# Sum of messages: rows of groups 6 to 10 fetched into the array that x is later loaded into

### Which function is being tuned?

```python
def _gat_forward(x, edge_index, W_e, W_r, a):
    src, dst = edge_index
    h_e = jnp.einsum('nf,hfd->hnd', x, W_e)
    h_r = jnp.einsum('nf,hfd->hnd', x, W_r)
    ...  # score of each edge from h_r[src], h_r[dst]; leaky_relu; softmax over the edges of a source
    att = ex / (denom + EPS)
    msg = att[:, :, None] * jnp.transpose(h_e[:, dst], (1, 0, 2))
    out = jax.ops.segment_sum(msg, src, num_segments=N)
    return out.reshape(N, HEADS * D)

x = x + _gat_forward(_layernorm(x), edge_index, W_e, W_r, a)
x = x + ffn(_layernorm(x))
```

### What does the change do?

The rows of groups 6 to 10 no longer go to the buffers that groups 0 to 4 leave; they go to `x_sb` (`spare`), which is five groups' rows long. They are asked for as soon as VectorE has made the first step of the carry between strips (`carry_ask`), without a wait for a weighed tile. From group 11 on the six buffers are used in turn again: group 11 takes group 0's, and so on. The semaphores of a row buffer are shared with the spare places, so a second fetch under one semaphore waits for the first to land. The memory clear of x's last block moves from group 1 to group 11; the loads of x stay where they were, one block per group from group 6 on.

```diff
--- before.py
+++ after.py
@@ -724,7 +724,7 @@
         early_out = [sem(f"early_out{j}") for j in range(RING)]
         ask, rows_up, cols_down = sem("carry_ask"), sem("carry_rows"), sem("carry_cols")
         shift_done, exped, att_turned, att_kept = sem("max_subtracted"), sem("exped"), sem("att_turned"), sem("att_kept")
-        k.update(att_turned=att_turned, att_kept=att_kept)
+        k.update(att_turned=att_turned, att_kept=att_kept, carry_ask=ask)
         order = ORDER
         use = lambda n, t: GT * n + t + min(max(n - PICK_AT + 1, 0), TG + 1)
 
@@ -774,6 +774,8 @@
                 for t in range(GT - 1):
                     pool.indirect_dma_start(k["msg_rows"][:, n, t * F:(t + 1) * F], None, he_d,
                                             bass.IndirectOffsetOnAxis(ap=k["target"][:, q + t:q + t + 1], axis=0)).then_inc(k["msg_rows_in"][n], 16)
+            for j in range(FLAT):
+                pool.wait_ge(early_out[j], 16 * len(range(j, G, RING)))
 
         def on_vector(dve):
             link = k["dve_chain"].on(dve)
@@ -1079,8 +1081,28 @@
         logit, kept = sem("logit_parts_done"), sem("logit_parts_kept")
         first_tile = message_tile
         loaded = k["msg_row_loaded"]
-        rows_landed = lambda n: 16 * (GT - 1) * (n // ROWS + 1)
-        row_loaded = lambda n: 16 * (n // ROWS + 1)
+        spare = x_sb[:, :, :].rearrange("p (r t) (c h d) -> p r t c h d", t=GT, c=CH, h=2)
+        SPARE = NB // GT
+        FIXED = ROWS + SPARE
+
+        def home(n):
+            if n < ROWS:
+                return n
+            return n - ROWS if n < FIXED else (n - SPARE) % ROWS
+
+        def times_used(n):
+            if n < FIXED:
+                return 1 + n // ROWS
+            return 1 + (n - SPARE) // ROWS + (home(n) < SPARE)
+
+        def place(n):
+            return spare[:, home(n)] if ROWS <= n < FIXED else g[:, home(n)]
+
+        def lodger(n):
+            return n - FIXED if n < FIXED + ROWS else n - ROWS
+
+        rows_landed = lambda n: 16 * (GT - 1) * times_used(n)
+        row_loaded = lambda n: 16 * times_used(n)
         slot_of = lambda o: (o + 1) % SLOTS
         block_at = lambda i: NB - 1 - i
         FIRST = NB - SLOTS
@@ -1105,15 +1127,24 @@
                     sp.wait_ge(freed, turn[t])
                     sp.nop().then_inc(opened, 1)
 
-            sp.wait_ge(ends_counted, 1)
+            def load_row(n):
+                lo = first_tile(n) // GT * P
+                sp.dma_start(place(n)[:, GT - 1, :, :, :].rearrange("p c h d -> p (c h d)"),
+                             early_d[lo:lo + P, :]).then_inc(loaded[home(n)], 16)
+
+            sp.wait_ge(k["carry_ask"], 1)
+            for n in range(ROWS, FIXED):
+                sp.wait_ge(loaded[home(n)], row_loaded(home(n)))
+                load_row(n)
             for done in range(G):
                 open_group(done)
-                n = done + ROWS
-                if n >= G:
-                    continue
-                r, lo = n % ROWS, first_tile(n) // GT * P
-                sp.dma_start(g[:, r, GT - 1, :, :, :].rearrange("p c h d -> p (c h d)"), early_d[lo:lo + P, :]).then_inc(loaded[r], 16)
-                b = n - 2 * AHEAD
+                if done < ROWS:
+                    if done < SPARE:
+                        sp.wait_ge(loaded[done], row_loaded(ROWS + done))
+                    load_row(done + FIXED)
+                elif FIXED <= done < G - ROWS:
+                    load_row(done + ROWS)
+                b = done - ROWS
                 if 0 <= b < NB:
                     if b == NB - 1:
                         sp.wait_ge(clear, 1)
@@ -1139,11 +1170,17 @@
                 pool.affine_select(out=sum_parts[:, :], in_=sum_parts[:, :], compare_op=ALU.not_equal, fill=1.0,
                                    base=-32 * c, pattern=[[-1, 32]], channel_multiplier=1).then_inc(gate_made, 1)
                 pool.wait_ge(gate_made, c + 3)
-            for n in range(AHEAD, G):
-                r, q = n % ROWS, first_tile(n)
+            pool.wait_ge(k["carry_ask"], 1)
+            for n in range(ROWS, G):
+                r, q = home(n), first_tile(n)
+                if n < FIXED:
+                    pool.wait_ge(got[r], rows_landed(r))
+                elif n < FIXED + ROWS and r < SPARE:
+                    pool.wait_ge(got[r], rows_landed(ROWS + r))
                 for t in range(GT - 2, -1, -1):
-                    pool.wait_ge(made, GT * (n - ROWS) + GT - t)
-                    pool.indirect_dma_start(g[:, r, t, :, :, :].rearrange("p c h d -> p (c h d)"), None, he_d,
+                    if n >= FIXED:
+                        pool.wait_ge(made, GT * lodger(n) + GT - t)
+                    pool.indirect_dma_start(place(n)[:, t, :, :, :].rearrange("p c h d -> p (c h d)"), None, he_d,
                                             bass.IndirectOffsetOnAxis(ap=k["target"][:, q + t:q + t + 1], axis=0)).then_inc(got[r], 16)
             pool.wait_ge(rden_ready, 1)
             for b in range(NB):
@@ -1223,7 +1260,7 @@
                 weight = att[:, tg * GT + t, :, strip, :]
                 if 0 < GT * n + GT - 1 - t < GT * (AHEAD + 2):
                     dve.wait_ge(made, GT * n + GT - 1 - t)
-                dve.tensor_tensor(msgs[:, r, t, :, :, 0:D], g[:, n % ROWS, t, :, :, :], bcast(weight, 3, D),
+                dve.tensor_tensor(msgs[:, r, t, :, :, 0:D], place(n)[:, t, :, :, :], bcast(weight, 3, D),
                                   ALU.mult).then_inc(made, 1)
 
             for n in range(G):
@@ -1236,11 +1273,12 @@
                 dve.tensor_tensor(hot[:, r, :, :], bcast(k["iota"][:, :], 1, GT), bcast(k["local"][:, q:q + GT], 2, P),
                                   ALU.is_equal).then_inc(hots, 1)
                 dve.tensor_copy(msgs[:, r, :, :, :, D], att[:, tg * GT:(tg + 1) * GT, :, strip, :]).then_inc(hots, 1)
-                dve.wait_ge(got[n % ROWS], rows_landed(n))
-                dve.wait_ge(loaded[n % ROWS], row_loaded(n))
+                dve.wait_ge(got[home(n)], rows_landed(n))
+                dve.wait_ge(loaded[home(n)], row_loaded(n))
                 for t in range(GT - 1, -1, -1):
                     weigh(n, t)
-                if n == 1:
+                if n == FIXED:
+                    dve.wait_ge(made, GT * FIXED)
                     dve.memset(x_sb[:, NB - 1, :], 0.0).then_inc(clear, 1)
                 if n == 0:
                     dve.wait_ge(ends, 1)
```

### What does the profiler show before the change?

How to read it: one execution, slowest core, us unless ns; L and a number is a source line. 1 busy time by engine, 2 the same in 40 slices (tenths; PEclk the granted TensorE clock), 3 DMA queues, 4 the chain that set the end, 5 groups by cost and what they waited for, 6 DMA issues and landing times. The chain is left out here.

```text
span 1503.3 us, 23782 instructions
## 1 busy us (share of the span) xinstructions
PE 1282.8 (85%) x6730; PEld 824.2 (55%) x6805; DVE 1104.0 (73%) x2258; ACT 734.9 (49%) x1237; POOL 756.8 (50%) x858
## 2 busy tenths in 40 slices
PE   6999966989999999999967787789878857899985
PEld 2555533555555555555536576667666733677762
DVE  8988876999999899998989566667666777121216
ACT  5555415888888888888861000000000172555541
POOL 1201035666666666666536655565556410466651
PEclk9999978999999999999987889899889956899998
DMA  8223358888888888888838877676667127344478
GB/s 229 99 113 139 129 186 239 277 256 259 288 259 279 274 272 274 270 276 274 262 96 221 276 268 246 214 232 223 207 211 245 60 98 266 107 132 134 131 252 310
DMA packets 141701, 322.60 MB, mean 215 GB/s; under 512 B 30163, under 2 KB 46279, under 8 KB 141595
## 3 DMA queue, kind: packets, MB, share of 16 engines
q0 software_dynamic: 62816, 212.87, 45.4%
q1 hardware_dynamic: 74524, 103.15, 20.3%
q10 hardware_dynamic: 4256, 5.24, 1.0%
HBM read 255.27 MB, written 65.93 MB: 214 GB/s over the span
## 5 line engine op out<-in xcount | busy, mean ns | idle before, releaser
L1308 PE MATMUL m_ps<-msg,hot 128*128 128x260 f32 x1344 | 332.2, 406 | 67.0 <-issue 57.7
L1308 PEld LDWEIGHTS m_ps<-msg,hot 128*128 128x128 f32 x1344 | 271.9, 203 | 127.4 <-issue 83.3
L1146 POOL DMA_INDIRECT rows<-he_d,target x234 | 230.3, 984 | 145.5 <-DVE msg L1226 79.0
L1005 ACT ACTIVATE rows<-rows,raw_a 128x512 f32<-128x512 f32 x336 | 273.5, 814 | 11.2
L929 PE MATMUL gs_ps<-room,hot_t 128*128 x944 | 263.0, 384 | 11.6 <-issue 5.8
L1003 ACT ACTIVATE rows<-d_ps 128x512 f32<-128x512 f32 x336 | 195.7, 583 | 106.6 <-PE d_ps L942 60.4
L794 DVE TENSOR_TENSOR rows<-rows 128x512 f32<-128x512 f32 x336 | 229.7, 684 | 10.7 <-ACT rows L1005 5.0
L1226 DVE TENSOR_TENSOR msg<-rows,room 128x512 f32<-128x512 f32 x336 | 211.9, 683 | 0.8
L765 POOL DMA_INDIRECT x_sb<-table_d,target x150 | 152.2, 1015 | 100.1 <-PE d_ps L942 69.1
L1163 ACT COPY room<-m_ps 128x520 f32<-128x520 f32 x20 | 11.8, 592 | 376.0 <-PE m_ps L1308 296.6
L790 DVE TENSOR_TENSOR x_sb<-x_sb,gs_ps 128x512 f32<-128x512 f32 x204 | 138.8, 681 | 31.7 <-PE lin_ps L933 12.0
(11 more groups left out here) (342 smaller groups left out, 1784.5 us busy)
## 6 DMA issues: line engine op xcount, KB each, us to landing
rows<-early_d SPq DMA_DIRECT2D x84, 256.0 KB
early_d<-x_sb SPq DMA_DIRECT2D x51, 256.0 KB
x_sb<-local_d SPq DMA_DIRECT2D x84, 128.0 KB
early_d<-rows SPq DMA_DIRECT2D x33, 256.0 KB
table_d<-rows POOLq DMA_DIRECT2D x10, 520.0 KB, 3.3
both_d<-rows POOLq DMA_DIRECT2D x10, 520.0 KB, 4.2
he_d<-he SPq DMA_DIRECT2D x20, 256.0 KB, 2.0
both_d<-he SPq DMA_DIRECT2D x20, 256.0 KB, 2.3
```

The source lines that it names most:

```text
L1005: act.activation(uv[:, j, c, :], ab[:, j, c, :], ACT.Identity, bias=raw[:, 0, c:c + 1], scale=raw[:, 1, c:c + 1]).then_inc(ur, 1)
L1146: pool.indirect_dma_start(g[:, r, t, :, :, :].rearrange("p c h d -> p (c h d)"), None, he_d, bass.IndirectOffsetOnAxis(ap=k["target"][:, q ...
L1308: last = pe.matmul(m_ps[:, bass.ds(slot[t], 1), j, 0:HEADS // 2 * HW].rearrange("p a f -> p (a f)"), hot[:, r, t, :], halves[:, r, t, j, : ...
```

### How fast was the old version?

| what | before |
|---|---|
| time, median of 3 runs | 1503.83 us |
| the profiled execution's own time | 1505.08 us |
| its span | 1503.3 us |
| TensorE busy | 1282.8 us (85%) |
| VectorE busy | 1104.0 us (73%) |
| GpSimd busy | 756.8 us (50%) |
| ScalarE busy | 734.9 us (49%) |
| DMA moved | 322.60 MB, 215 GB/s |

### What happened to the run time?

Run time stayed within half a per cent, up by 0.24%.

Over 40 executions of each kernel the changed one took 1510.26 us (median; 1502.95 to 1516.51) and the one before 1506.36 us (1499.39 to 1513.22): 1.0024 times the time, with a 95% interval of 1.0014 to 1.0035. It is slower, by 3.9 us. The profiled execution of the changed kernel has a span of 1512.9 us, 9.6 us over that of before, so it shows the loss larger than the median does; it is one draw from a spread of 13.6 us.

What follows compares the result with a forecast made beforehand. The prediction took TensorE's pace to limit the message-summing stage. The 4 us lead was to be spent in a wait of 10.94 us, sum 0 us, giving 1503.0 us, no change, with a range of 1496.0 to 1508.0 us.

Steps and rivals of the forecast that it cites:

- No row is waited for: Message-summing stage: the weighing, which reads the rows, idled 0.8 us in 336 instructions, so rows are already there.
- Nothing lies on the path, since TensorE's pace limits the lead: Early in the stage, VectorE resumes at 843.74 us after 10.94 us on TensorE, then GpSimd; earlier rows change neither.
- The 4 us gained are spent in the wait behind them, sum 0: Stage start: the lead of 4 us is spent in a wait of 10.94 us; sum 0 us, give or take 1.
- The way to a slower end: Early in the stage, five extra groups' traffic lengthens a TensorE stall, giving about 1514 us; chance of slower 0.22.

### Why was the prediction wrong?

The prediction was 1503.0 us, no change, within 1496 to 1508 us; measured were 1510.26 us, against 1506.36 us for the kernel before in the same series.

**The main cause.** VectorE may write a message buffer again only when TensorE's counter of summed tiles allows it. While GpSimd's indirect gathers are being made in this stage, that counter rises late, and it catches up only 1.2 to 3.5 us (in the two profiled executions) after GpSimd has run out of free row buffers and ended its last gather. The passes themselves weren't missing: in the kernel before VectorE went on at 843.74 us for a tile whose passes had ended at 825.68 us, in the changed one at 848.42 us for a tile whose passes had ended at 820.53 us, and each time the counter made up eight tiles within 0.42 us. The change gives GpSimd five groups more to gather before it runs out. Its first run of gathers reaches without a stop from 801 to 845 us, and VectorE begins its eighth group at 848.42 us, where the kernel before began its tenth at 843.74 us. Afterwards GpSimd, the engine with the longest chain of work here, stands idle until VectorE has caught up: 18.61 us in the profiled execution, 11.01 us in another, where the kernel before waited 4.33 us at the start of the stage and then 4.84 us. GpSimd's last gather begins at 1181.5 us instead of 1174.5, and TensorE's last matmul of the stage at 1209.5 instead of 1198.8.

That the gathers are the carrier is shown by taking the change apart. With the gathers early and SyncE's loads held back it cost as much as the whole (1.0031 times the kernel before, 1.0016 to 1.0045; the whole in the same series 1.0031, 1.0015 to 1.0046). With the gathers held back and everything else kept it cost nothing that can be measured (1.0003, 0.9985 to 1.0021; this in another series, and its interval and that of the whole overlap a little, from 1.0015 to 1.0021). That the gathers hold the counter up, and not the bytes, is shown by plain loads of other rows, of the same size and from the same queue, put in the place of the gathers of the kernel before: that kernel took 1400.58 us instead of 1493.83, no tile was counted more than 0.02 us late, and TensorE had no idle time in the stage.

**No row is waited for: right.** The weighings stood idle for 0.8 us before the change and 0.6 us after. So there was nothing for earlier rows to win.

**Nothing lies on the path, since TensorE's pace limits the lead: this step failed.** The prediction read that VectorE resumed at 843.74 us on TensorE and that GpSimd, which had run out of buffers, went on after that, and took TensorE's pace as given. The order was read rightly, but the wait wasn't for TensorE's pace: the awaited tile had been summed 18 us earlier, and only its counting was late. And the order is half of a circle. The counter caught up from 843.71 us on, 2.56 us after GpSimd's last gather had ended (841.15 us), and in the changed kernel from 848.28 us on, 3.46 us after (844.82 us). The kernel before has 16 such places in the stage, where seven or eight tiles are counted within half a microsecond, each 1.9 to 2.8 us after the end of GpSimd's latest gather. So the counter was released when GpSimd ran out, and a change to how much GpSimd may gather moved the release. The Trainium skill, page "Perfetto Trace Analysis", section "DMA Instruction — SWDGE (GPSIMD)", says that the profiler's end of such an instruction is the end of the descriptor writing and not of the transfer; here the gathers' queue went on moving data until 843.4 and 847.0 us, which agrees with it.

**The 4 us gained are spent in the wait behind them, sum 0: mis-sized.** Gained at the start were the 4.33 us of GpSimd's first wait. What stood against them was not 0: the long wait is 18.61 us in the profiled execution, in the place of two ordinary ones of 4.84 and 5.02 us. That is 4.4 us more than the three waits of before together (18.61 less 14.19), and over the stage GpSimd's waits came to 82.5 us instead of 79.0. By the median the loss was 3.9 us.

**The way to a slower end was named, for a wrong reason.** The prediction priced a lengthened stall of TensorE at about 1514 us and put it down to traffic. One stall was lengthened: from 821 to 848 us instead of 830 to 844 us, by the single passes in TensorE's timeline. But plain loads at 387 GB/s stalled nothing, so traffic isn't the reason; the late counter under the gathers is. Much of the lengthening is given back, since TensorE then runs undisturbed while GpSimd waits: 32.54 us in one burst, where the kernel before had 16.94.

**The lead matters only once.** The lead is how many groups GpSimd may fetch ahead of VectorE's weighing. Cutting it in the kernel before from six groups to four left the time as it was (1.0009, 0.9995 to 1.0024) and GpSimd's waits too (78.3 us instead of 79.0). In the long middle of the stage each round gathers as many groups as it weighs, so the account per group is the same: three gathers at 0.98 us and 0.30 us of issue, 3.84 us, and 79.0 us of waits over 78 groups, 1.01 us, make 4.85 us; 78 of them are 378 us, close to the 375 us from GpSimd's first wait (799.7 us) to its last gather (1174.5 us). That account would have told at once where the time of the stage goes.

What stays open: why the counter rises late while gathers are made, and why TensorE's passes come singly once it does; of the 10.7 us by which TensorE's last matmul is later in the profiled pair, 3.7 arise behind the last gather (28.0 us instead of 24.3) and weren't traced; and the long wait varies from execution to execution (18.61, 14.70 and 11.01 us with eleven groups), so its share of the median can't be given to the microsecond.

### What carries over to other kernels?

When engine A waits for B and C waits for A, ask also what released B: set the end of every long idle time beside the last instruction of each other engine, in several rounds, before calling one of them the pace. Check too whether B had done the awaited work when the wait began: a counter that is raised late looks like a slow engine. A deeper prefetch of rows that nobody waits for isn't free: it lets the fetching engine run longer in one go, and if that disturbs the consumers they lag by more when it stops. Test a suspected contention by swapping the way of the transfer and keeping its bytes, which told the two apart here by 93 us.

### What was not expected of the hardware?

Indirect gathers from GpSimd hold up the counter that TensorE raises. In the kernel before, TensorE ran 67 passes in 15.10 us beside the gathers, but its tiles were counted later and later, up to 18 us behind their passes. Once eight ended tiles weren't counted yet, it went on by single passes, 0.7 to 2.1 us apart from 831 to 843 us, at the same shape and with no wait that the profile names; when the counter had caught up it started 69 passes in 16.94 us. With plain loads on the same queue, at a higher rate (387 GB/s), no tile was counted more than 0.02 us late and TensorE was never idle. The Trainium skill, page "SBUF — State Buffer", section "Who interferes with whom", says that DMA never contends with a compute engine. The plain loads here agree with it (TensorE idle 0.0 us), and so do the 67 passes beside the gathers. The late counter and the single passes behind it aren't covered by it, and no run shows where they arise. Whether it is GpSimd's work on a gather or the scattered rows that does it wasn't tried.

TensorE's granted clock followed the stalls: in the kernel before it was 1.00 from 818 to 830 us, in a burst, and 0.50 (1.2 of 2.4 GHz) from 836 to 843.7 us, in the stall that had begun before it fell. With plain loads it stayed at 1.00 from 836 to 870 us, where TensorE was busy all 34.00 us.
